# Layer 0's second gate multiply moved from VectorE to GpSimd

## What was changed

For layer 0's jobs of lane 0, ScalarE copies the up half from PSUM to hj in SBUF; VectorE's first gate operation writes its result back into tj; GpSimd multiplies tj by hj into hj. TensorE's next up matmul waits for VectorE's first operation and ScalarE's copy, no longer for hj. TensorE's flip still waits for hj. GpSimd walks the same plan as the others, so its multiply stands in order with its dBx and its indirect transfers. Before the next tanh ScalarE waits for GpSimd's multiply, since both use tj. Layer 1's jobs stay as they were.

```diff
--- before.py
+++ after.py
@@ -477,6 +477,12 @@
 
             return k - 1 if i == 0 and k and lanes[0][k][0] == lanes[0][k - 1][0] == 1 else k
 
+        def pool_gates(i, k):
+
+            return i == 0 and lanes[0][k][0] == 0
+
+        first_on_dve = sum(j[0] == 0 for j in lanes[0])
+
         def seg_tiles(s):
             return (SEGS[s][2] - SEGS[s][1]) // P
 
@@ -535,6 +541,7 @@
         tile_in = [[sem(f"tile_in{i}{s}") for s in range(4)] for i in range(2)]
         tile_full, tile_copied = [sem(f"tile_full{i}") for i in range(2)], [sem(f"tile_copied{i}") for i in range(2)]
         gu_full, tanh_ready = [sem(f"gu_full{i}") for i in range(2)], [sem(f"tanh_ready{i}") for i in range(2)]
+        u_ready = sem("u_ready")
         a_ready, hj_ready = [sem(f"a_ready{i}") for i in range(2)], [sem(f"hj_ready{i}") for i in range(2)]
         out_rows = [[sem(f"out_rows{i}{s}") for s in range(YR)] for i in range(2)]
 
@@ -691,6 +698,12 @@
                     if F > 1:
                         pool.wait_ge(xn_ready, F - 1)
                     pool.tensor_tensor(rstd[:, c0:c1], vpe[:, c0:c1], mhalf[:, c0:c1], ALU.pow).then_inc(rstd_ready, 1)
+                elif kind == "gate" and pool_gates(*a):
+                    i, k = a
+                    hid = HID[lanes[i][k][0], lanes[i][k][2]]
+                    pool.wait_ge(u_ready, k + 1)
+                    pool.wait_ge(a_ready[i], k + 1)
+                    pool.tensor_tensor(hj[i][:, k % 2, 0:hid], tj_of(i, k), hj[i][:, k % 2, 0:hid], ALU.mult).then_inc(hj_ready[i], 1)
                 elif kind == "scatter":
                     l, b, i = a
                     c, k = divmod(i, TOPK)
@@ -867,7 +880,11 @@
                     if k == 0:
                         pe.wait_ge(scaled, 1)
                     elif gated_before(i, k):
-                        pe.wait_ge(hj_ready[i], gated_before(i, k))
+                        if pool_gates(i, gated_before(i, k) - 1):
+                            pe.wait_ge(a_ready[i], gated_before(i, k))
+                            pe.wait_ge(u_ready, gated_before(i, k))
+                        else:
+                            pe.wait_ge(hj_ready[i], gated_before(i, k))
 
                     def transpose_tile(j):
                         l, b, what, t = lanes[i][j]
@@ -1114,6 +1131,8 @@
 
                     if first is not None and what == "routed":
                         copy_tile(first)
+                    if i == 0 and k and pool_gates(i, k - 1):
+                        act.wait_ge(hj_ready[i], k)
                     if 2 * hid > 512:
 
                         act.wait_ge(gate_full, wide_before[k] + 1)
@@ -1121,6 +1140,11 @@
                     act.wait_ge(gu_full[i], k + 1)
                     if ahead is not None and lanes[i][ahead][2] == "routed":
                         copy_tile(ahead)
+                    if pool_gates(i, k):
+                        if k >= 2:
+                            act.wait_ge(bank_full, flip_use[i, k - 2])
+                        up = pU[:, 0:hid] if 2 * hid > 512 else gate_bank(i, k)[:, hid:2 * hid]
+                        A(hj[i][:, k % 2, 0:hid], up, ACT.Copy).then_inc(u_ready, 1)
                     if 2 * hid <= 512:
                         A(tj_of(i, k), gate_bank(i, k)[:, 0:hid], ACT.Tanh).then_inc(tanh_ready[i], 1)
                 elif kind == "flip":
@@ -1383,6 +1407,12 @@
                     hid = HID[l, what]
                     up = pU[:, 0:hid] if 2 * hid > 512 else gate_bank(i, k)[:, hid:2 * hid]
                     dve.wait_ge(tanh_ready[i], k + 1)
+                    if pool_gates(i, k):
+                        dve.scalar_tensor_tensor(out=tj_of(i, k), in0=tj_of(i, k), scalar=1.0, in1=gate_bank(i, k)[:, 0:hid],
+                                                 op0=ALU.add, op1=ALU.mult).then_inc(a_ready[i], 1)
+                        continue
+                    if i == 0 and k == first_on_dve:
+                        dve.wait_ge(hj_ready[i], k)
                     if k >= 2:
                         dve.wait_ge(bank_full, flip_use[i, k - 2])
                     dve.scalar_tensor_tensor(out=hj[i][:, k % 2, 0:hid], in0=tj_of(i, k), scalar=1.0, in1=gate_bank(i, k)[:, 0:hid],
```

## The program it belongs to

```python
xn = _layernorm(x)
s = _L0_attn_ref(xn, ...)              # a selective scan over 1024 tokens, 256 channels, 16 states
g = _silu(_L0_ffn_ref(xn, ...))        # mixture of experts
x = x + s * g
xn = _layernorm(x)
s = _L1_attn_ref(xn, ...)
g = _silu(_L1_ffn_ref(xn, ...))
return x + s * g

# layer 0's mixture: 8 experts, top 2, hidden 352 each, and a shared one of hidden 192
def _swiglu(t, a, b, c):
    return jax.nn.silu(t @ a) * (t @ c) @ b
for e in range(E):
    y = y + comb[:, e:e + 1] * _swiglu(xt, w1[e], w2[e], w3[e])
return y + _swiglu(x, sw1, sw2, sw3)
```

## Where the time went without the edit

| what | value |
|---|---|
| measured time | 1194.65 us |
| the profiled execution | 1190.47 us, span 1188.7 us |
| TensorE matmul busy | 905.5 us (76%) |
| VectorE busy | 964.8 us (81%) |
| ScalarE busy | 612.6 us (52%) |
| GpSimd busy | 595.5 us (50%) |
| chain that ended last | PE 31%, DVE 31%, POOL 14%, issue 12%, ACT 7%, DMA 4% |

### One profiled run, no edit

How to read it: one execution, slowest core, us unless ns; L and a number is a source line. 1 busy time by engine, 2 the same in 40 slices (tenths; PEclk the granted TensorE clock), 3 DMA queues, 4 the chain that set the end, 5 groups by cost and what they waited for, 6 DMA issues and landing times.

```text
span 1188.7 us, 16957 instructions
## 1 busy us (share of the span) xinstructions
PE 905.5 (76%) x4540; PEld 640.8 (54%) x4540; DVE 964.8 (81%) x1811; ACT 612.6 (52%) x1593; POOL 595.5 (50%) x415
## 2 busy tenths in 40 slices
PE   3475788876677868776887788778776789789678
PEld 1343466645455645554655566555554566566456
DVE  3796878998999888967989797969679987977555
ACT  2443555564557545643666565645455555555233
POOL 1338225767436633784237333785785647325500
PEclk9976898988898889988999999989888898989789
DMA  9944345445534534563535434455754456446101
GB/s 280 288 118 119 74 96 105 129 127 151 128 96 113 125 88 119 130 152 105 122 91 135 126 96 114 121 154 130 180 128 101 106 135 162 100 101 143 46 4 32
DMA packets 168650, 144.71 MB, mean 122 GB/s; under 512 B 15680, under 2 KB 135536, under 8 KB 168560
## 3 DMA queue, kind: packets, MB, share of 16 engines
q10 hardware_dynamic: 39776, 67.47, 25.4%
q1 hardware_dynamic: 121104, 60.43, 17.9%
q0 software_dynamic: 7680, 15.74, 4.4%
HBM read 106.88 MB, written 36.70 MB: 121 GB/s over the span
## 4 chain that ended last, share of the span: by engine, by line
PE 31%; DVE 31%; POOL 14%; issue 12%; ACT 7%; DMA 4%; ACTq 1%; DVEq 0%; SPq 0%; POOLq 0%
DVE pA L1352 11%; PE pM L935 5%; POOL dBx L748 5%; POOL gy L722 5%; PE pH L845 4%; PE pM L925 3%; PE p L900 3%; DVE hj L1388 3%; POOL rows_in L706 3%; PE pG L897 2%; PE pU L898 2%; DVE hj L1400 2%; PE pH L913 2%; DVE hc L1360 1%; PE pG L900 1%
## 5 line engine op out<-in xcount | busy, mean ns | idle before, releaser
L748 POOL TENSOR_TENSOR dBx<-dtx,bcb 128x1024 f32<-128x1024 f32 (+1 forms) x144 | 304.9, 2117 | 403.7 <-DVE pA L1352 384.6
L1352 DVE TENSOR_TENSOR_SCAN pA<-pA,carry,dBx 128x512 f32<-128x512 f32 (+1 forms) x160 | 162.9, 1064 | 44.5 <-ACT pA L955 22.6
L845 PE MATMUL pH<-const,hc 128*128 128x128 f32 x1024 | 159.0, 301 | 50.3 <-DVE hc L1360 45.0
L955 ACT ACTIVATE pA<-dt,am 128x512 f32<-128x512 f32 (+1 forms) x288 | 173.8, 638 | 33.2 <-DVE hc L1360 25.0
L1352 DVE TENSOR_TENSOR_SCAN pA<-pA,dBx 128x512 f32<-128x512 f32 x128 | 149.8, 1216 | 39.5 <-POOL dBx L748 31.5
L925 PE MATMUL pM<-const,hj 128*128 128x128 f32 (+3 forms) x636 | 131.0, 304 | 46.2 <-DVE hj L1400 21.7
L1360 DVE TENSOR_TENSOR hc<-pA,bcb 128x1024 f32<-128x1024 f32 (+1 forms) x144 | 159.3, 1106 | 5.0
L845 PEld LDWEIGHTS pH<-const,hc 128*128 128x128 f32 x1024 | 125.7, 154 | 69.3 <-DVE hc L1360 51.5
L706 POOL DMA_INDIRECT rows_in<-xn,slots x120 | 129.8, 1082 | 30.3 <-issue 27.1
L1135 ACT ACTIVATE yj<-pM 128x128 f32<-128x128 f32 x236 | 65.5, 277 | 142.7 <-PE pM L935 140.7
L925 PEld LDWEIGHTS pM<-const,hj 128*128 128x128 f32 (+3 forms) x636 | 74.3, 141 | 118.3 <-issue 72.9
(11 more groups left out here) (201 smaller groups left out, 1526.5 us busy)
## 6 DMA issues: line engine op xcount, KB each, us to landing
bcb<-bc_rows ACTq DMA_DIRECT2D x112, 512.0 KB
rows_out<-yj SPq DMA_DIRECT2D x236, 64.0 KB
xg<-rows_in SPq DMA_DIRECT2D x176, 64.0 KB
bcb<-bc_rows ACTq DMA_DIRECT2D x32, 256.0 KB
rows_in<-gy SPq DMA_DIRECT2D x8, 512.0 KB, 8.5
mixed<-s_st SPq DMA_DIRECT2D x12, 256.0 KB, 2.4
so<-rows_out SPq DMA_DIRECT2D x6, 512.0 KB, 6.1
sr<-mixed SPq DMA_DIRECT2D x6, 512.0 KB, 7.7
```

The source lines that it names most:

```text
L748: pool.tensor_tensor(dBx[:, N % 2, :, 0:t1 - t0], dtx[q % 2][:, :, t0:t1], row, ALU.mult).then_inc(dBx_ready, 1)
L845: last = mm(pH[:, half, c * DI + k * P:c * DI + (k + 1) * P], hc[:, N % 2, k, t * P:(t + 1) * P], ident, is_transpose=True, start=(n == 0 ...
L955: A(pA[:, k, 0:t1 - t0], dt[q % 2][:, k, t0:t1], ACT.Exp, scale=am[:, k, n:n + 1]).then_inc(decay_ready, 1)
L1352: dve.tensor_tensor_scan(pA[:, k, 0:w], pA[:, k, 0:w], dBx[:, N % 2, k, 0:w], carry[:, k, N % NS:N % NS + 1] if N in carry_after else 0.0, ...
```

## Timing with the edit

Slower: a run takes 1.9% more time than it did.

The changed kernel takes 1215.62 us (median of 10 runs, 1209.36 to 1223.41) against 1192.35 us for the kernel before (10 runs, 1189.68 to 1194.9). The ratio is 1.0189, 95% interval 1.0163 to 1.0215: slower by 1.9%, about 22.5 us. I forecast 1201 us, 0.5% slower.

The account below looks back on a forecast made before the run. In layer 0 no single engine was taken to bound the kernel: PE, VectorE and GpSimd wait for one another, GpSimd taking over when issuing indirect transfers. 1194.7 - 20 + 3 + 24 gave about 1201 us, range 1178 to 1226.

Parts of the forecast that it names:

- the multiply costs GpSimd about 0.93 us for 352 columns, 105 us in all: Layer 0, GpSimd: 124 added multiplies, estimated from dBx at 0.93 us (352 columns) and 0.6 us (192), 105 us, usually in idle time.
- the loaded steps lose 24 us (30 steps at 0.8 us): Layer 0 steps where indirect transfers fill GpSimd: every multiply lengthens the step, some 30 steps at 0.8 us, 24 us lost.
- VectorE's relief and TensorE's shorter waits give back 20 us: Layer 0: 59 us of multiplies leave VectorE, TensorE's hj waits shorten by about 0.5 us each; a third, 20 us, returns.
- ScalarE's copies cost 3 us on the path: Layer 0, ScalarE: 124 added copies, at most 464 ns each, 58 us, mostly in idle time; 3 us on the path.
- hj waits behind the queue and holds up TensorE, in order: Layer 0's loaded steps: hj waits behind GpSimd's full queue, holding up in-order TensorE; part of the 24 us loss.

## Looking back

### Why the prediction missed

**The main cause.** GpSimd's queue is nearly full in the steps in which it issues indirect transfers, and there the multiplies lengthen the steps by what they last, less the little idle time that was left: 43.2 us of multiplies, 12.6 us of idle time used up, 32.8 us of growth with some 2 us of longer transfers and sums. (A step is taken here from one dBx of GpSimd to the next.) With the change applied to the 48 jobs in such steps the kernel took 1226.13 us, ratio 1.0293; with it applied to the other 76 jobs it took 1187.64 us, ratio 0.9986. With GpSimd's multiply cut to 16 columns in all 124 jobs the ratio fell from 1.0189 to 1.0043. With the multiply moved forward in GpSimd's queue at full length it stayed at 1.0179, though GpSimd then stood still for its inputs, 14.8 us in the steps with transfers instead of 4.5. So it is the duration of GpSimd's work that costs; in these steps its waits together became shorter (20.0 to 7.4 us), so a price of the multiply's place does not show in them. In the trace all 32.8 us of the loss lie in the 46 step lengths with transfers, and the four steps with seven transfers but no multiply kept their length within 0.02 us.

**Step: the multiply costs GpSimd about 0.93 us for 352 columns, 105 us in all.** Right: 966 ns, 110.5 us. The Trainium skill, "GPSIMD Engine Reference", section 4.1, puts elementwise work with two inputs at about twice VectorE's time; 966 against 521 ns is 1.85 times.

**Step: the loaded steps lose 24 us (30 steps at 0.8 us).** The mechanism was right and the size too small: 32.8 us. There are 46 such step lengths and 48 multiplies in them, 0.71 us a step, so it was the number of steps that I had too small, and not the price of one. A step with seven transfers and one multiply grew by 0.87 us, but one with two multiplies by 2.4 us, which is 0.7 more than twice that; in both steps of this kind the 0.7 lies in one indirect transfer, which took 1.62 and 1.57 us where its neighbours took 0.95. What held it is open. The Trainium skill, "Perfetto Trace Analysis", section "GPSIMD Engine Instruction", advises to time GpSimd by the spacing of starts rather than by reported spans. The trace agrees: one multiply, at 512.05 us of the changed kernel's trace, is reported with 0.94 us, the next start comes 0.88 us later, and 0.87 is what the step grew by.

**Step: VectorE's relief and TensorE's shorter waits give back 20 us.** This is the step that failed. The steps without transfers gave back 5.1 us in the changed kernel, and 3.3 us with the change made only there, a gain that the timed runs don't show (ratio 0.9986, 0.9949 to 1.0023). I had taken a third of the 59 us of VectorE's work with no row that showed in which steps it would come back. The jobs' chain had only been moved: the multiply takes 0.45 us longer on GpSimd and hj arrives through one more engine. With the multiply cut to 16 columns the steps without transfers gave back 13.5 us instead of 5.1, so its length had eaten part of the gain there too. TensorE's wait ahead of the routed gate matmul did fall, from 49.8 to 27.9 us, as I had argued. But its transposes now waited 74.1 us for GpSimd's hj (21.7 for VectorE's before), and ScalarE's tanh 68.3 us, which it had never done. In steps with transfers, which GpSimd bounds, VectorE's relief brought nothing. And the relief itself was smaller: VectorE lost 59.2 us of multiplies, but its busy time fell only from 964.8 to 923.0 us, by 41.8.

**Step: ScalarE's copies cost 3 us on the path.** No run contradicts it: with the copies alone the kernel took 1197.38 us, ratio 1.0029 (0.9995 to 1.0063), about 3.5 us of 1192, but the interval reaches from nothing to 7.5 us.

**Step: hj waits behind the queue and holds up TensorE, in order.** The waits are there, up to 7 us, but no cost beside the queue's length was found for them. Moving 31 multiplies ahead took 31 us from the scans' waits for the decay and added 46 us to their waits for dBx, and no time was won.

The direction was right. The sum was 7 us where 22.5 were measured, because the gain was put four times too large (20 against 5.1 us) and the queue's cost a quarter too small (24 against 32.8). In the traces the kernel is 22.2 us longer: 32.8 less 5.1, and less another 5.5 before the first and behind the last of these steps, where the change moves no work. The lower granted clock (0.870 against 0.899) is no cause that these runs bear out: the kernel with the 16-column multiply has a clock of 0.868 at a span of 1192.0 us.

Open: why the kernel with only the 48 jobs in steps with transfers changed lost more than the full change, and its steps without transfers grew by 8.6 us. A second buffer for tj, which would take away ScalarE's wait for GpSimd, wasn't tried; with the 16-column multiply that wait was still 47.8 us and the kernel 0.4% slower, so most of that wait goes with little loss.

### What to carry to other kernels

An engine that is idle for half of the span can be full in the very steps that matter. Before work is moved to it, split the steps by what else that engine does in them, and count the moved work at full price where it has no idle time, and a relief on the other side as nothing where the other side isn't what bounds the step. Where an engine bounds a step, expect little of moving work within its queue: the one move tried here won nothing, and only taking work out of it helped.

### What the runs showed of the hardware

GpSimd holds VectorE up where VectorE takes both inputs from SBUF. Instructions of VectorE that the change doesn't touch became longer once GpSimd had more to do. The view of one line, ca, in the changed kernel (min, median and max ns):

```profile
L1327 DVE SCALAR_TENSOR_TENSOR ca<-xs,cw,ca x48: 744/752/2776, 15.2 to 865.4; 128x512 f32<-128x512 f32 x48
```

The same line in the kernel before:

```profile
L1303 DVE SCALAR_TENSOR_TENSOR ca<-xs,cw,ca x48: 742/752/774, 15.1 to 840.3; 128x512 f32<-128x512 f32 x48
```

The median is the same and the longest went from 774 to 2776 ns. Others, zs and xc among them (mean 1382 to 1845 ns and 1451 to 1827), grew too, while y shrank (1764 to 1308). Together they are part of the 17 us by which VectorE's busy time fell less than its work. How it looks in time, with the multiply on VectorE from SBUF:

```profile
198.87 1.39 DVE L1409 TENSOR_TENSOR hj<-tj,hj 128x352 f32<-128x352 f32 x1
```

GpSimd at that moment, in the same kernel:

```profile
197.50 2.37 POOL L755 TENSOR_TENSOR dBx<-dtx,bcb 128x1024 f32<-128x1024 f32 x1
```

GpSimd's dBx ends at 199.87 us; VectorE's multiply, 0.53 us long when alone, ends at 200.26. It was held until dBx was done, or nearly. All 124 multiplies of this kernel go the same way: 16 are longer than the usual 0.53 or 0.36 us, and each of these overlaps a product of 1024 columns on GpSimd (dBx or gy); of the other 108 none does. Indirect transfers beside them did not make them longer. The Trainium skill, "SBUF — State Buffer", section "Who interferes with whom", says that an instruction of VectorE with both inputs in SBUF contends with GpSimd's reads, and that the second one waits for the whole of the first; the trace agrees with its 1.39 us. With the up half read from PSUM the same multiply never took more than 523 ns, neither in the kernel before nor with the copies alone, though in each 19 of the 124 overlap such a product. It goes the other way round too. In the kernel with the 16-column multiply GpSimd has this one, which usually takes 0.22 us:

```profile
487.87 1.23 POOL L706 TENSOR_TENSOR hj<-tj,hj 128x16 f32<-128x16 f32 x1
```

VectorE at that moment, until 489.03 us:

```profile
486.59 2.44 DVE L1359 TENSOR_TENSOR dt<-dt,xs 128x1024 f32<-128x1024 f32 x1
```

All seven of these multiplies that took over 1 us overlap such an instruction of VectorE (dt, or xc), with 1024 columns.

So an operand copied from PSUM to SBUF for GpSimd's sake makes the instruction dearer for VectorE too: 25 us more of VectorE's time for 124 multiplies (70.6 and 13.9 against 47.9 and 11.3 us), in a kernel that, its copies included, was 1.0% slower.
